# Layer 0 feed-forward: the row's clip moved to ACT, the product's clip read from PSUM

### What is the reference?

```python
def act_quant(x):
    scale = 128 / clip(max(abs(x), axis=-1), 1e-5)
    return clip(round(x * scale), -128, 127) / scale

x = layernorm(x)                      # 2048 x 256
gate = act_quant(x) @ weight_quant(w_gate).T      # 2048 x 1024
up = act_quant(x) @ weight_quant(w_up).T
h = silu(gate) * up
y = act_quant(fwht(h)) @ weight_quant(w_down).T   # fwht: Walsh-Hadamard over 1024
x = x_before + y
```

### What does the change do?

The row's clip goes from DVE to ACT: after the rounding, `Relu(MAGIC + 127 - xr)` gives 127 - min(level, 127), and the later copy of the turned levels out of PSUM, which was a plain copy, computes 127 minus that. The rounding of the product writes back into `ps_f` in PSUM instead of into `rounded` in SBUF, and DVE's clip of the product reads it there; the next tile's transform, which overwrites `ps_f`, waits for that clip instead of for the rounding. The two dequantisation factors are computed by two DVE operations of one column instead of one of two columns. `a_rec` gets a second buffer, and two more constants are set.

```diff
@@ -1303,13 +1303,13 @@
         gate_w, up_w = (wq[n][:, :].rearrange("p (c f) -> p c f", c=KC) for n in range(2))
         down_w = wq[2][:, :].rearrange("p (c f) -> p c f", c=NF)
         had = core.had
-        magic = sb("magic", [P, 1])
+        magic, clip_at, top_level = (sb(n, [P, 1]) for n in ("magic", "clip_at", "top_level"))
         xn = [sb(f"xn{u}", [P, D]) for u in range(2)]
         xr = sb("xr", [P, D])
         shift = sb("shift", [P, B])
         xq = sb("xq", [P, D], BF16)
         xqT = [sb(f"xqT{u}", [P, KC, P], BF16) for u in range(2)]
-        a_max, a_rec = [sb(f"a_max{u}", [P, 1]) for u in range(2)], sb("a_rec", [P, 1])
+        a_max, a_rec = ([sb(f"{n}{u}", [P, 1]) for u in range(2)] for n in ("a_max", "a_rec"))
         deq = [sb(f"deq{u}", [P, 2]) for u in range(2)]
         b_max, b_rec = sb("b_max", [P, 1]), sb("b_rec", [P, 1])
         b_deq = [sb(f"b_deq{u}", [P, 1]) for u in range(2)]
@@ -1318,7 +1318,6 @@
         fly = sb("fly", [P, FF])
         mixed = [sb(f"mixed{u}", [P, FF]) for u in range(2)]
         mixedT = sb("mixedT", [P, FF])
-        rounded = sb("rounded", [P, FF])
         hq = sb("hq", [P, FF], BF16)
         hqT = sb("hqT", [P, FF], BF16)
         ps_g = core.ps(f"{name}_ps_g", [P, FF], F32, st)
@@ -1350,7 +1349,8 @@
         def _(pool):
             rstd_in_parts(pool, core, rstd_done)
             pool.memset(core.zeros[:, :], 0.0).then_inc(zeroed, 1)
-            pool.memset(magic[:, :], MAGIC).then_inc(const_done, 1)
+            for n, value in ((magic, MAGIC), (clip_at, MAGIC + 127.0), (top_level, 127.0)):
+                pool.memset(n[:, :], value).then_inc(const_done, 1)
 
             def butterflies(t, u):
 
@@ -1379,15 +1379,12 @@
                 dve.drain()
                 dve.tensor_scalar(a_max[u][:, :], a_max[u][:, :], 1e-5, 1.0 / 128, ALU.max, ALU.mult)
                 dve.drain()
-                dve.reciprocal(a_rec[:, :], a_max[u][:, :]).then_inc(x_scaled, 1)
-                dve.tensor_scalar(deq[u][:, :], w_mean[:, 0:2], a_max[u][:, :], None, ALU.mult)\
-                   .then_inc(deq_done, 1)
-
-            def clip_x(t):
-                dve.wait_ge(x_rounded, t + 1)
-                if after(t, 1):
-                    dve.wait_ge(xqT_put, t)
-                dve.tensor_scalar(xq[:, :], xr[:, :], MAGIC, 127.0, ALU.subtract, ALU.min).then_inc(xq_done, 1)
+                if after(t, 2):
+                    dve.wait_ge(x_rounded, t - 1)
+                dve.reciprocal(a_rec[u][:, :], a_max[u][:, :]).then_inc(x_scaled, 1)
+                for n in range(2):
+                    dve.tensor_scalar(deq[u][:, n:n + 1], w_mean[:, n:n + 1], a_max[u][:, :], None, ALU.mult)\
+                       .then_inc(deq_done, 1)
 
             def gate_times_up(t, u):
                 dve.wait_ge(silu_done, t + 1)
@@ -1411,7 +1408,7 @@
                 dve.wait_ge(round_done, t + 1)
                 if after(t, 1):
                     dve.wait_ge(hqT_put, 2 * t)
-                dve.tensor_scalar(hq[:, :], rounded[:, :], MAGIC, 127.0, ALU.subtract, ALU.min).then_inc(hq_done, 1)
+                dve.tensor_scalar(hq[:, :], ps_f[:, :], MAGIC, 127.0, ALU.subtract, ALU.min).then_inc(hq_done, 1)
 
             def add_to_x(t, u):
                 dve.wait_ge(y_put, t + 1)
@@ -1421,8 +1418,6 @@
                 row_stats(dve, core, t)
 
             def tile(t, u):
-                if ahead(t, 3):
-                    clip_x(t + 3)
                 if ahead(t, 2):
                     gate_times_up(t + 2, u)
                 scale_h(t, u)
@@ -1435,14 +1430,11 @@
             dve.wait_ge(rstd_done, 1)
             shifts(0, FIRST)
             measure_x(0, 0)
-            clip_x(0)
             dve.wait_ge(rstd_done, 2)
             shifts(FIRST, B)
             measure_x(1, 1)
-            clip_x(1)
             gate_times_up(0, 0)
             measure_x(2, 0)
-            clip_x(2)
             gate_times_up(1, 1)
             measure_x(3, 1)
             over_x_pipe(dve, tile)
@@ -1460,18 +1452,25 @@
                 act.wait_ge(x_scaled, t + 1)
                 if after(t, 1):
                     act.wait_ge(xq_done, t)
-                act.activation(xr[:, :], xn[u][:, :], ACT.Identity, bias=magic[:, :], scale=a_rec[:, :])\
+                act.activation(xr[:, :], xn[u][:, :], ACT.Identity, bias=magic[:, :], scale=a_rec[u][:, :])\
                     .then_inc(x_rounded, 1)
+
+            def clip_x(t):
+                act.wait_ge(x_rounded, t + 1)
+                if after(t, 1):
+                    act.wait_ge(xqT_put, t)
+                act.activation(xq[:, :], xr[:, :], ACT.Relu, bias=clip_at[:, :], scale=-1.0).then_inc(xq_done, 1)
 
             def copy_xqT(t, u):
                 act.wait_ge(xqT_put, t + 1)
                 if after(t, 2):
                     act.wait_ge(up_put, t - 1)
-                act.activation(xqT[u][:, :, :].rearrange("p c t -> p (c t)"), ps_xqT, ACT.Copy).then_inc(xqT_done, 1)
+                act.activation(xqT[u][:, :, :].rearrange("p c t -> p (c t)"), ps_xqT, ACT.Identity, bias=top_level[:, :],
+                               scale=-1.0).then_inc(xqT_done, 1)
 
             def silu(t, u):
                 act.wait_ge(gate_put, t + 1)
-                act.wait_ge(deq_done, t + 1)
+                act.wait_ge(deq_done, 2 * t + 2)
                 if after(t, 1):
                     act.wait_ge(prod_done, t)
                 act.activation(gate[:, :], ps_g[:, :], ACT.Silu, scale=deq[u][:, 0:1]).then_inc(silu_done, 1)
@@ -1484,9 +1483,7 @@
 
             def round_h(t):
                 act.wait_ge(b_scale, t + 1)
-                if after(t, 1):
-                    act.wait_ge(hq_done, t)
-                act.activation(rounded[:, :], ps_f[:, :], ACT.Identity, bias=magic[:, :], scale=b_rec[:, :])\
+                act.activation(ps_f[:, :], ps_f[:, :], ACT.Identity, bias=magic[:, :], scale=b_rec[:, :])\
                     .then_inc(round_done, 1)
 
             def copy_hqT(t, half):
@@ -1510,24 +1507,30 @@
                     round_x(t + 4, u)
                 if ahead(t, 5):
                     norm(t + 5, 1 - u)
+                if ahead(t, 4):
+                    clip_x(t + 4)
 
             act.wait_ge(shift_done, 1)
             norm(0, 0)
             norm(1, 1)
-            act.wait_ge(const_done, 1)
+            act.wait_ge(const_done, 3)
             round_x(0, 0)
+            clip_x(0)
             round_x(1, 1)
             copy_xqT(0, 0)
+            clip_x(1)
             norm(2, 0)
             copy_xqT(1, 1)
             silu(0, 0)
             round_x(2, 0)
+            clip_x(2)
             act.wait_ge(shift_done, 2)
             norm(3, 1)
             copy_xqT(2, 0)
             silu(1, 1)
             round_x(3, 1)
             norm(4, 0)
+            clip_x(3)
             over_x_pipe(act, tile)
             copy_hqT(B - 1, 0)
             copy_hqT(B - 1, 1)
@@ -1570,7 +1573,7 @@
                 if half == 0:
                     pe.wait_ge(mixT_done, 2 * t + 2)
                     if after(t, 1):
-                        pe.wait_ge(round_done, t)
+                        pe.wait_ge(hq_done, t)
                 for c in range(half * NF // 2, (half + 1) * NF // 2):
                     last = pe.matmul(ps_f[:, c * P:c * P + P], mixedT[:, c * P:c * P + P], had[:, :], start=True, stop=True)
                 if half:
```

### What does the profiler show before the change?

The page is one execution under the profiler, slowest core; times in us unless marked ns, Lnnn a source line. Parts: engine busy times, 40 slices in busy tenths (PEclk is TensorE's granted clock), DMA queues, the critical chain, the costliest instruction groups (busy, mean ns, idle before and its releaser), DMA issues. The chain is left out here.

```text
span 1593.2 us, 29325 instructions
## 1 busy us (share of the span) xinstructions
PE 1359.9 (85%) x7991; PEld 850.6 (53%) x7992; DVE 1047.0 (66%) x2409; ACT 795.0 (50%) x2354; POOL 633.9 (40%) x658
## 2 busy tenths in 40 slices
PE   5889995778689697999979999888995999968993
PEld 3555552555444253675545666564663666654661
DVE  5898886787568746224648888844334888864224
ACT  4676763666500045331028888723442888833330
POOL 3113411999477313760021111114435664214661
PEclk9999997999899689999979999958997999998997
DMA  5130002300100230985100000421442111412224
GB/s 188 49 107 23 22 9 94 122 0 0 53 0 0 60 115 14 287 283 173 52 28 23 23 26 22 163 64 47 130 121 80 48 53 33 172 54 63 83 82 165
DMA packets 96447, 124.80 MB, mean 78 GB/s; under 512 B 11117, under 2 KB 76464, under 8 KB 96112
## 3 DMA queue, kind: packets, MB, share of 16 engines
q1 hardware_dynamic: 85760, 95.80, 18.9%
q0 software_dynamic: 10608, 28.07, 6.1%
HBM read 91.31 MB, written 33.43 MB: 78 GB/s over the span
## 5 line engine op out<-in xcount | busy, mean ns | idle before, releaser
L717 ACT ACTIVATE l0a_prob<-l0a_ps_s,l0a_neg_max 128x128 f32<-128x128 f32 x512 | 137.9, 398 | 70.8 <-DVE l0a_neg_max L559 63.2
L717 ACT ACTIVATE l2a_prob<-l2a_ps_s,l2a_neg_max 128x128 f32<-128x128 f32 x512 | 138.7, 402 | 26.7 <-DVE l2a_neg_max L559 22.0
L1160 ACT ACTIVATE l3a_prob<-l3a_ps_s,l3a_neg_max 128x256 f32<-128x256 f32 x256 | 104.5, 483 | 33.0 <-DVE l3a_neg_max L1074 31.5
L219 POOL TENSOR_TENSOR ln_rstd<-ln_var_eps,minus_half 128x4 f32<-128x4 f32 (+1 forms) x14 | 23.1, 1656 | 238.9 <-POOLq L183 208.7
L559 DVE TENSOR_REDUCE l2a_neg_max<-l2a_ps_s 128x4 f32<-128x512 f32 x128 | 85.7, 684 | 20.5 <-PE l2a_ps_s L815 19.6
L502 POOL TENSOR_TENSOR l2a_k_head<-l2a_kT,head_of_row 128x512 f32<-128x512 f32 x32 | 33.1, 1054 | 158.0 <-DMA l2a_kT<-k_rows 158.0
L568 DVE COPY l0a_probT<-l0a_ps_t 128x512 f32<-128x512 f32 x128 | 84.7, 683 | 14.5 <-PE l0a_ps_t L827 14.4
L1074 DVE TENSOR_REDUCE l3a_neg_max<-l3a_ps_s 128x2 f32<-128x512 f32 x128 | 84.0, 680 | 13.4 <-PE l3a_ps_s L1211 12.4
L559 DVE TENSOR_REDUCE l0a_neg_max<-l0a_ps_s 128x4 f32<-128x512 f32 x128 | 85.5, 683 | 8.2 <-PE l0a_ps_s L815 7.5
L502 POOL TENSOR_TENSOR l0a_k_head<-l0a_kT,head_of_row 128x512 f32<-128x512 f32 x32 | 32.6, 1040 | 137.9 <-DMA l0a_kT<-k_rows 137.9
L1819 PE MATMUL l1a_ps_y<-l1a_kv,l1a_tap 128*128 128x512 f32 x192 | 84.1, 601 | 3.7 <-POOL l1a_kv L1791 3.7
(11 more groups left out here) (475 smaller groups left out, 3543.1 us busy)
## 6 DMA issues: line engine op xcount, KB each, us to landing
l1f_w_gu<-in_l1f_w_gu SPq DMA_DIRECT2D x32, 352.0 KB, 6.5
expert_results<-zeros SPq DMA_DIRECT2D x1, 8320.0 KB, 26.3
l1f_got<-expert_results SPq DMA_DIRECT2D x16, 512.0 KB, 4.4
expert_results<-l2f_y_sb SPq DMA_DIRECT2D x47, 128.0 KB, 1.7
l1f_w_d<-in_l1f_w_d SPq DMA_DIRECT2D x32, 176.0 KB
l2f_w_gu_all<-in_l2f_w_gu SPq DMA_DIRECT2D x1, 4096.0 KB, 14.1
l3f_w_gu_all<-in_l3f_w_gu SPq DMA_DIRECT2D x1, 4096.0 KB, 14.0
l3f_got<-expert_results SPq DMA_DIRECT2D x16, 256.0 KB, 5.5
```

Source lines behind the costliest of these rows:

```text
L717: last = act.activation(prob[4 * c + j][:, r * P:r * P + P], ps_s[j][:, r * P:r * P + P], ACT.Exp, bias=neg_max[:, j, r:r + 1])
L1160: last = act.activation(prob[4 * c + j][:, m * D:m * D + D], ps_s[j][:, m * D:m * D + D], ACT.Exp, bias=neg_max[:, j, m:m + 1])
```

### How long did it take before?

| what | value |
|---|---|
| time, median of 3 runs | 1587.24 us (1581.56 to 3211.22) |
| span of the profiled execution | 1593.2 us |
| mean granted TensorE clock over the span | 0.933 |
| stretch 264 to 404 us, PE busy | 102.22 us of 140.00 |
| the same, VectorE (DVE) busy | 105.36 us |
| the same, ScalarE (ACT) busy | 89.75 us |
| the same, GpSimd (POOL) busy | 127.54 us |

### Faster or slower?

Run time went up by 0.54%.

| what | before | after |
|---|---|---|
| time, median of 18 runs each | 1584.53 us | 1592.02 us |
| ratio | 1 | 1.0054, 95% interval 1.0032 to 1.0076 |
| profiled execution: own time, span | span 1593.2 us | 1593.75 us, span 1591.6 us |
| stage, from its first reciprocal root on GpSimd to that of the next stage, profiled execution | 263.54 to 420.17: 156.63 us | 265.21 to 428.65: 163.44 us |

The ratio is 8.6 us on 1584.53 (5.1 to 12.0); it compares fast runs alone, so the one run before that took 3211.22 us is not in it. The two whole spans can't show it: executions of one kernel differ by more than this (spans of 1586.1 to 1604.5 us for the kernel after), and the profiled one of before is the longer. The stage itself, the layer 0 feed-forward, shows it: 163.44 - 156.63 = 6.81 us.

A forecast was written before the change was run, and what follows sets the result against it. The prediction took a closed chain without slack through ACT, PE and DVE, 8.28 us a tile in the layer 0 feed-forward loop, as the bound. It added the Relu's 6.0 us to 1587.24, giving 1593 us, range 1578 to 1603.

The forecast's parts named there:

- the pace is set by a chain from ACT over PE and DVE back to ACT: Layer 0 feed-forward loop: a closed chain without slack sets 8.28 us a tile; POOL (GpSimd), 8.0 us a tile, does not.
- The strongest way named to a faster kernel: Layer 0 feed-forward: POOL sets the pace, its subtraction falls to its twin's time, 16 x 0.36 = 5.8 us less, about 1581.
- DVE's saving brings nothing: Loop: DVE loses its row clip, 1.21 us on average, but the gated product waits for SiLU, not for DVE.
- the product's clip, which the next transform now awaits, is even: Layer 0 feed-forward: DVE's clip of the product, now awaited by the next transform, was taken as costing no extra time.
- the Relu costs what the norm does: ACT, between norm and copy of `mixedT`: the 256-column Relu adds 0.50 us in twelve loop tiles, 6.0 us.
- the tail, without a Relu, takes no more time: End of the layer 0 feed-forward: the tail runs without the Relu; no added time was counted for it.
- The start: Start of the layer 0 feed-forward stage: taken as even, neither gain nor loss.

### Why the kernel became slower, and what of the prediction held

The main cause is shown: in the layer 0 feed-forward the Relu that clips the row stands on a closed chain of waits (rounding of the product on ACT, norm, Relu, copy of `mixedT`, PE's turn, second copy, SiLU, gated product, maximum, next rounding) and lengthens each of the loop's tiles from 8.28 to 8.68 us. With the row's clip alone moved to ACT, the period was 8.71 us on average and the kernel 1.0054 times as long (1.0020 to 1.0087), like the whole change (1.0054, 1.0032 to 1.0076). With the row's clip alone put back on DVE the period was 8.28 (the whole time, 1.0018 with 0.9987 to 1.0048, decides nothing there), and with the Relu moved into the gap between ACT's two copies of `mixedT` it was 8.28 as well, at a ratio of 0.9999 (0.9975 to 1.0023).

- That the pace is set by a chain from ACT over PE and DVE back to ACT, and not by GpSimd, though GpSimd was busy for 127.54 of 140 us: held. GpSimd's slow subtraction fell from 1632 to 1270 ns, a gain of 0.36 us a tile, and its waiting for the product rose from 7.9 to 16.7 us. The strongest way named to a faster kernel, GpSimd's pace, is thereby out: even with the Relu off the chain the period stayed at 8.28 us.
- That DVE's saving brings nothing: held. DVE lost its clip of the row, 1.21 us, and its two factors took 2 x 0.20 us instead of 0.55; the gated product's wait for SiLU rose from 11.4 to 38.5 us over the stage. With all of DVE's savings and the Relu in the gap the ratio was 0.9999.
- That the product's clip, which the next transform now awaits, is even: held in the loop, where the clip from PSUM ended 1.08 us before the transform began (0.80 us with the row's clip back on DVE). At the end of the stage it missed. There nothing hides the last product's clip: it took 1.23 us from PSUM where it took 0.69 from SBUF, PE turned its result 2.50 us after the start of the rounding instead of 1.98 (1.99 with the row's clip alone moved to ACT, where the product's clip reads SBUF), and from the last rounding to the next stage it was 0.51 us longer.
- That the Relu costs what the norm does, 12 x 0.50 = 6.0 us: this term was mis-sized. It holds ACT for 0.40 us, not 0.50. The twelve intervals that carry it grew by 4.91 us together: eleven by 0.40, the last by 0.54, as no norm stands there between the rounding of the row and the Relu that reads it. The norm was the wrong row to take: it has the same shape but two per-partition operands, scale and bias, and takes 588 ns; the Relu has one and takes 498. The copy of the turned levels out of PSUM shows the same step, 383 ns without such an operand and 473 with one. The Trainium skill, "ScalarE: Activation LUTs", section "What ACT_TABLE_LOAD costs", gives 280 ns + 0.833 ns a column for one such operand, about 93 ns more for a second, and an overlap of about 93 ns between neighbours: an estimate from that page is 493 and 586 ns and a hold of 400, and this trace agrees (498, 588, 0.40 us).
- That the tail, without a Relu, takes no more time: missed. One interval there took 8.94 us instead of 7.30, as TensorE was granted a lower clock (0.59 and 0.57 in the two stretches of the transform, 1.00 before) and the transform took 3.96 us from start to end instead of 2.33. That 1.64 us came in both profiles with the Relu on the chain (the whole change, and the row's clip alone moved to ACT) and in none of the three without it, one execution each, so it seems to go with the later schedule; why the clock fell there stays open, as PE's work ahead of it was nearly the same in the kernels before and after. A lower clock isn't new to the tail: in all five profiles the stage's last product with the down weights took 1.75 to 1.89 us, where the one of the tile before took 1.05 (granted clock 0.50 from 416 to 419 us in the kernel before).

The start gained 0.33 us, which also had been taken as even. In sum the stage is 6.81 us longer (-0.33 + 4.91 + 0.09 + 1.64 - 0.01 + 0.51), inside the 5.1 to 12.0 us by which the timed runs are longer. The forecast of 1593 us lay so near the 1592.02 partly by luck: it stood on 1587.24 us, where 18 runs of the kernel before gave 1584.53, and the Relu's term, too large by 1.1 us, stood against the 1.64 and 0.51 that were left out. The interval of the timed runs is too wide to check terms of this size; only the stage's timeline does.

### What carries over to other kernels?

Before you move work from one engine to another, find the closed chain that repeats with the loop's period, and see whether the new instruction lands between two of its links or in a wait: the same 0.40 us cost the loop 4.9 us in one slot and nothing in another. The engine with the highest busy share need not set the pace; a gain there shows up as waiting if the chain runs past it. Price a new instruction by a row with the same operands, not only the same shape.

### What did the runs show of the hardware?

- An operation on ACT with a per-partition bias took about 0.09 us longer than one without: the turned copy of 256 columns out of PSUM took 383 ns as a plain copy and 473 with a bias and the constant scale -1. In the loop that was absorbed by the slack ahead of the rounding, whose wait for DVE fell from 0.27 to 0.18 us.
- DVE's clip of the product, as long as it read SBUF, lengthened whichever GpSimd operation it met: 1632 ns for one subtraction before, 1450 and 1384 for two operations with the row's clip on ACT alone, 1270 for all once it read PSUM. DVE's clip of the row, also in SBUF, was on the other end of it: 0.29 us at the start of the stage with GpSimd idle, 1.21 on average; with the product's clip read from PSUM it took 0.58 on average. The Trainium skill, "SBUF — State Buffer", section "Who interferes with whom", counts operations of this kind (a tensor and scalars) among those that can take the port pair which GpSimd uses, and says that whoever comes first keeps it; the trace agrees, as either side was lengthened: with the row's clip on ACT alone, one clip of the product took 0.68 us beside a GpSimd operation of 1.81, another 1.79 beside one of 1.53.
- With GpSimd idle DVE's clip of the product from SBUF took 0.69 us, in its company 1.00 us on average (1.25, and up to 1.80, with the row's clip on ACT alone); from PSUM it took 1.21 to 1.23 us in either case.
